# Running maxima of the attention layers formed in PSUM, one weights bank instead of two

### Which function is being tuned?

```python
src, dst = edge_index
# first attention layer (8 heads)
m = jax.nn.leaky_relu(xl[src] + xr[dst] + ee, 0.2)
logits = jnp.einsum('eho,ho->eh', m, att)
lmax = jax.ops.segment_max(logits, dst, num_segments=N)
exl = jnp.exp(logits - lmax[dst])
denom = jax.ops.segment_sum(exl, dst, num_segments=N)
msg = xl[src] * (exl / (denom[dst] + 1e-16))[:, :, None]
out = jax.ops.segment_sum(msg, dst, num_segments=N)
# second and third (4 heads, 1 head)
e = a_src[src] + a_dst[dst]
e = jnp.where(e > 0, e, 0.2 * e)
m = jax.ops.segment_max(e, dst, num_segments=N)
e = jnp.exp(e - m[dst])
# ... then the same sums
```

### Which lines change?

In all three attention layers the forward scan, the backward scan and the maximum with the value carried in work on a PSUM bank (`running_bank`) rather than on the SBUF tile `running`. In the first attention layer that bank is the one of the logits itself, of which there are now two; in the other two it is a bank of its own (4), the leaky operation writes its result back to the bank of the logits, and the last maximum goes to SBUF. The subtraction reads one operand from PSUM. The two banks of transposed weights become one (3). The waits of TensorE that guard these banks are changed with them. What is computed is the same.

```diff
--- before.py
+++ after.py
@@ -1668,7 +1668,6 @@
         starts = tile("starts", [L, GE + 1])
         cont = tile("cont", [L, GE])
         lanes = tile("lanes", [L, GE])
-        running = tile("running", [L, GE])
         weights = tile("weights", [P, 2, TPG, L])
         fend = tile("fend", [L, BATCH])
         carry = tile("carry", [H, 2, BATCH + 1])
@@ -1685,13 +1684,15 @@
             z = tile("z", [P, 2, GE])
             window = tile("window", [W, D + H])
         else:
+            running = tile("running", [L, GE])
             src_cols = tile("src_cols", [P, TPG, L])
             dst_cols = tile("dst_cols", [2 * W, BATCH // 2, L])
 
         term_bank = sb.psum[:, 0, :]
         rows_bank = sb.psum[:, 1, :]
-        lane_bank = [sb.psum[0:L, 2 if full else k, :] for k in range(2)]
-        weights_bank = [sb.psum[:, 3 + k, 0:TPG * L] for k in range(2)]
+        lane_bank = [sb.psum[0:L, 2 + 2 * k if full else k, :] for k in range(2)]
+        running_bank = lane_bank if full else [sb.psum[0:L, 4, :]] * 2
+        weights_bank = sb.psum[:, 3, 0:TPG * L]
         window_bank = sb.psum[0:W, 5, 0:D + H]
         window_T = [sb.psum[:, 6 if full else 5 + k, :] for k in range(2)]
         carry_bank = sb.psum[0:H, 7, 0:BATCH]
@@ -1804,7 +1805,7 @@
                         act.wait_ge(s.weights_T, g.uses(BATCH))
                         if not full and g.back(2 * BATCH).exists():
                             act.wait_ge(s.scattered, g.back(BATCH).times(1))
-                        act.activation(weights[:, q].rearrange("p t l -> p (t l)"), weights_bank[q], ACT.Copy).then_inc(s.weights_out, 1)
+                        act.activation(weights[:, q].rearrange("p t l -> p (t l)"), weights_bank, ACT.Copy).then_inc(s.weights_out, 1)
                     g = t.back(LAG)
                     if g.exists() and full:
                         act.wait_ge(s.weights_out, g.uses(BATCH))
@@ -1865,9 +1866,9 @@
                 def head_logits(g):
                     j = g.slot(BATCH)
                     pe.wait_ge(s.leaky, g.times(1, 1))
-                    if j == 0 and g.back(BATCH).exists():
-                        pe.wait_ge(s.lanes_out, g.back(BATCH).uses(BATCH))
-                    pe.matmul(lane_bank[0], sb.att8[:, j], z[:, g.slot(2)], start=j == 0, stop=j == BATCH - 1).then_inc(s.logits, 1)
+                    if j == 0 and g.back(2 * BATCH).exists():
+                        pe.wait_ge(s.shifted, g.back(2 * BATCH).uses(BATCH))
+                    pe.matmul(lane_bank[g.half()], sb.att8[:, j], z[:, g.slot(2)], start=j == 0, stop=j == BATCH - 1).then_inc(s.logits, 1)
 
                 def dst_logits(g):
                     j = g.slot(BATCH)
@@ -1875,8 +1876,8 @@
                     if g.slot(2) == 0:
                         return
                     pe.wait_ge(s.onehotT[pair(g)], g.uses(8, 16))
-                    if j == 1 and g.back(AROUND + 1).exists():
-                        pe.wait_ge(s.leaky, g.back(AROUND + 1).uses(BATCH))
+                    if j == 1 and g.back(2 * BATCH).exists():
+                        pe.wait_ge(s.shifted, g.back(2 * BATCH).uses(BATCH))
                     settle(pe)
                     pe.matmul(lane_bank[g.half()], dst_cols[:, j // 2], onehotT[:, pair(g)], start=j == 1, stop=False).then_inc(s.edge_term, 2)
 
@@ -1946,10 +1947,10 @@
                     g = t.back(BATCH + 2)
                     if g.closes(0):
                         pe.wait_ge(s.weights_lane, g.uses(BATCH))
-                        wait_past(pe, s.message, g, 1, 1 - BATCH)
+                        wait_past(pe, s.message, g, 1, 0)
                         settle(pe)
                         for b in range(TPG):
-                            last = pe.transpose(weights_bank[g.half()][:, b * L:(b + 1) * L], lanes[:, piece(b)], sb.ident[0:L, 0:L])
+                            last = pe.transpose(weights_bank[:, b * L:(b + 1) * L], lanes[:, piece(b)], sb.ident[0:L, 0:L])
                         last.then_inc(s.weights_T, 1)
                     g = t.back(BATCH + 2)
                     if g.closes(0):
@@ -2008,18 +2009,19 @@
 
                 def running_max(g):
                     n = g.uses(BATCH)
+                    logits, highest = lane_bank[g.half()], running_bank[g.half()]
                     v.wait_ge(s.lanes_out, n)
                     if not full:
-                        v.scalar_tensor_tensor(lanes, lane_bank[g.half()], 0.2, lanes, ALU.mult, ALU.max).then_inc(s.leaky, 1)
+                        v.scalar_tensor_tensor(logits, logits, 0.2, lanes, ALU.mult, ALU.max).then_inc(s.leaky, 1)
                         v.wait_ge(s.leaky, n)
                     v.wait_ge(s.starts_in, g.uses(BATCH, 16))
-                    v.tensor_tensor_scan(running, starts[:, 0:GE], lanes, NEG, ALU.add, ALU.max).then_inc(s.running, 1)
+                    v.tensor_tensor_scan(highest, starts[:, 0:GE], logits, NEG, ALU.add, ALU.max).then_inc(s.running, 1)
                     v.wait_ge(s.running, n)
                     if g.back(BATCH).exists():
                         v.wait_ge(s.carry_psum, g.back(BATCH).uses(BATCH))
-                    v.tensor_scalar(fend, mask, running[:, GE - 1:GE], None, ALU.mult).then_inc(s.fend, 1)
+                    v.tensor_scalar(fend, mask, highest[:, GE - 1:GE], None, ALU.mult).then_inc(s.fend, 1)
                     v.wait_ge(s.fend, n)
-                    v.tensor_tensor_scan(running[:, ::-1], starts[:, GE:0:-1], running[:, ::-1], NEG, ALU.add, ALU.max).then_inc(s.backward, 1)
+                    v.tensor_tensor_scan(highest[:, ::-1], starts[:, GE:0:-1], highest[:, ::-1], NEG, ALU.add, ALU.max).then_inc(s.backward, 1)
 
                 def carry_on(g):
                     q, n = g.half(), g.uses(BATCH)
@@ -2040,12 +2042,13 @@
                     v.wait_ge(s.init, n)
                     v.wait_ge(s.backward, n)
                     v.wait_ge(s.cont_in, g.uses(BATCH, 16))
-                    v.scalar_tensor_tensor(running, cont, init, running, ALU.add, ALU.max).then_inc(s.maxima, 1)
+                    highest = running_bank[g.half()] if full else running
+                    v.scalar_tensor_tensor(highest, cont, init, running_bank[g.half()], ALU.add, ALU.max).then_inc(s.maxima, 1)
                     v.wait_ge(s.maxima, n)
-                    v.tensor_tensor(lanes, lanes, running, ALU.subtract).then_inc(s.shifted, 1)
+                    v.tensor_tensor(lanes, lanes if full else lane_bank[g.half()], highest, ALU.subtract).then_inc(s.shifted, 1)
                     if g.back(BATCH).exists():
                         v.wait_ge(s.factor, g.back(BATCH).uses(BATCH))
-                    v.tensor_scalar(growth, init, running[:, 0:1], 0.0, ALU.subtract, ALU.min).then_inc(s.factor_log, 1)
+                    v.tensor_scalar(growth, init, highest[:, 0:1], 0.0, ALU.subtract, ALU.min).then_inc(s.factor_log, 1)
 
                 def weigh(g):
                     j = g.slot(BATCH)
@@ -2053,7 +2056,7 @@
                     wait_past(v, s.scattered, g, 1, -1 if full else -3)
                     v.tensor_tensor(message[:, g.slot(2 if full else 4), :, 0:D].rearrange("p t (h c) -> p t h c", h=H),
                                     rows[:, g.slot(AROUND), :, 0:D].rearrange("p t (h c) -> p t h c", h=H),
-                                    weights_bank[g.half()].rearrange("p (t l) -> p t l", t=TPG)[:, :, j::BATCH].unsqueeze(3).broadcast_to([P, TPG, H, D // H]),
+                                    weights_bank.rearrange("p (t l) -> p t l", t=TPG)[:, :, j::BATCH].unsqueeze(3).broadcast_to([P, TPG, H, D // H]),
                                     ALU.mult).then_inc(s.message, 1)
 
                 def step(t):
```

### Where does the old version spend its time?

How to read it: one execution, slowest core, us unless ns; L and a number is a source line. 1 busy time by engine, 2 the same in 40 slices (tenths; PEclk the granted TensorE clock), 3 DMA queues, 4 the chain that set the end, 5 groups by cost and what they waited for, 6 DMA issues and landing times. The chain is left out here.

```text
span 6013.2 us, 90405 instructions
## 1 busy us (share of the span) xinstructions
PE 4652.1 (77%) x21959; PEld 3180.0 (53%) x21959; DVE 2694.9 (45%) x8261; ACT 1222.5 (20%) x3182; POOL 4041.0 (67%) x4164
## 2 busy tenths in 40 slices
PE   3788888647777776999999967577777757888877
PEld 2777777535655554444444433355555535555555
DVE  3222222221111113777777745455555545555555
ACT  2111111121111211222322256111111111111111
POOL 2777777447777775777777600677777747777775
PEclk9999999985555555999999967666666666565665
DMA  4333333243443443555555400345444433444443
GB/s 120 105 105 105 104 105 105 70 132 107 114 112 106 116 115 90 165 165 164 165 163 163 145 9 15 98 108 112 107 108 110 111 75 106 109 106 107 109 107 79
DMA packets 561920, 663.90 MB, mean 110 GB/s; under 512 B 197148, under 2 KB 392732, under 8 KB 560781
## 3 DMA queue, kind: packets, MB, share of 16 engines
q1 hardware_dynamic: 428493, 385.34, 21.4%
q0 software_dynamic: 133120, 275.45, 18.8%
HBM read 580.95 MB, written 86.19 MB: 111 GB/s over the span
## 5 line engine op out<-in xcount | busy, mean ns | idle before, releaser
L1781 POOL DMA_INDIRECT soft_rows<-table,sources x2496 | 2463.3, 987 | 1198.8 <-issue 1167.7
L1412 POOL DMA_INDIRECT sum_rows<-table,sources x832 | 785.6, 944 | 373.7 <-issue 370.4
L1078 POOL DMA_INDIRECT term_rows<-table,sources x832 | 791.9, 952 | 354.7 <-issue 354.7
L1912 PE MATMUL psum<-soft_onehot,soft_message 128*128 128x64 f32 x3328 | 648.7, 359 | 94.0 <-DVE soft_message L2054 89.5
L1912 PEld LDWEIGHTS psum<-soft_onehot,soft_message 128*128 128x128 f32 x3328 | 587.0, 266 | 174.8 <-issue 166.3
L1109 PE MATMUL psum<-term_onehot,term_term 128*128 128x64 f32 x1664 | 403.7, 424 | 189.8 <-DVE sums L1161 178.8
L1454 PE MATMUL psum<-sum_onehot,sum_rows 128*128 128x64 f32 x1664 | 361.9, 392 | 219.7 <-DMA sum_rows<-table,sources 214.8
L1109 PEld LDWEIGHTS psum<-term_onehot,term_term 128*128 128x128 f32 x1664 | 370.4, 328 | 243.5 <-issue 243.3
L1454 PEld LDWEIGHTS psum<-sum_onehot,sum_rows 128*128 128x128 f32 x1664 | 344.8, 304 | 275.9 <-issue 271.8
L1155 DVE TENSOR_TENSOR term_term<-psum,term_rows 128x512 f32<-128x512 f32 x208 | 143.9, 692 | 754.5 <-issue 404.1
L1908 PEld LDWEIGHTS psum<-soft_onehot,soft_weights 128*4 128x4 f32 (+1 forms) x3328 | 283.5, 108 | 309.1 <-issue 295.6
(11 more groups left out here) (241 smaller groups left out, 6670.0 us busy)
## 6 DMA issues: line engine op xcount, KB each, us to landing
soft_onehotT<-onehotsT SPq DMA_DIRECT2D x312, 256.0 KB
soft_onehot<-onehots SPq DMA_DIRECT2D x624, 128.0 KB
soft_attrs<-in_ea128T SPq DMA_DIRECT2D x208, 256.0 KB, 2.9
soft_rows<-table,sources POOLq DMA_INDIRECT x2496, 2.7
term_attrs<-in_ea64T SPq DMA_DIRECT2D x208, 128.0 KB
onehots<-term_onehot SPq DMA_DIRECT2D x208, 128.0 KB
sum_onehot<-onehots SPq DMA_DIRECT2D x208, 128.0 KB, 2.4
onehotsT<-sum_flat SPq DMA_DIRECT2D x208, 128.0 KB
```

The costliest lines, as they stand in the source:

```text
L1078: pool.indirect_dma_start(rows[:, k, t, :], None, io.table0[0:NCH * CN], bass.IndirectOffsetOnAxis(sb.sources[:, g * TPG + t:g * TPG + t + ...
L1412: pool.indirect_dma_start(rows[:, k, t, :], None, io.table1[0:NCH * CN], bass.IndirectOffsetOnAxis(sb.sources[:, g * TPG + t:g * TPG + t + ...
L1781: pool.indirect_dma_start(rows[:, k, t, :], None, table[0:NCH * CN], bass.IndirectOffsetOnAxis(sb.sources[:, g * TPG + t:g * TPG + t + 1], ...
L1912: last = pe.matmul(bank[:, 0:W], message[:, g.slot(4), b, :], onehot[:, k, b], start=b == 0, stop=b == TPG - 1)
```

### How long did it take before?

| | |
|---|---|
| median of 3 runs | 6027.32 us (6022.38 to 6031.33) |
| the profiled execution | 6015.58 us, its span 6013.2 us |
| TensorE matmul, busy share of the span | 77% |
| TensorE weight load | 53% |
| VectorE | 45% |
| ScalarE | 20% |
| GpSimd | 67% |
| gathers of the three attention layers (L1781), 2496 | 2463.3 us busy, 987 ns each; idle before them 1198.8 us |
| gathers of the two layers without attention (L1412, L1078), 832 each | 944 and 952 ns each |

### Did it help?

Change in run time: -1.0%.

With the change the kernel takes 5965.61 us in the median (5959.86 to 5968.17), against 6028.3 us for the kernel before beside it: a ratio of 0.9895, with a 95% interval of 0.9882 to 0.9908. The medians differ by 62.7 us.

The account below looks back on a forecast made before the run. GpSimd's row gathers were taken to bound the second and third attention layers. A gain of 53 us there (85% of 63 us) and 6 us in the first attention layer gave 5968 us, range 5920 to 6008 us.

Parts of the forecast that it names:

- The cause: Attention layers: VectorE's long SBUF-only operations hold gathers until they end, 1.17 us against 0.95 us with a PSUM operand.
- The pace: Last two attention layers: GpSimd's gathers set the pace, 1.292 and 1.284 us each against 1.248 us without attention.
- The sum: Last two attention layers: 37 and 26 us of excess gather time, 63 us, of which 85%, 53 us, is gained.
- The first attention layer: There the gathers' excess is 43 us, but TensorE is 94% busy and the leaky operation on z remains: 6 us gained.
- The moved waits and VectorE's load: Changed kernel: moved waits are on events long past; VectorE's work stays about the same, 55% busy, not the pacer.
- The prediction's way to the other side: Scans and subtraction slower in PSUM delay the gather ring's release, gathers' excess has another cause: about 6045 us; slower, chance 0.04.

### Why was the prediction right, and where a step missed?

**The cause.** The time fell from 6028.3 to 5965.61 us because VectorE's long operations with both inputs in SBUF had held up GpSimd's gathers, and gathers set the pace of the second and third attention layers. A gather that started under the backward scan took 1.17 us before and 0.94 us after, with the scan as long as it was (1.21 and 1.22 us). With only the operands put back into SBUF, and the new banks and waits kept, the kernel took 6028.25 us, the time before (ratio 1.0005, 0.9995 to 1.0015). With scans added to a layer without attention, the same scans cost 42.1 us more with both inputs in SBUF than with one in PSUM, and its gathers took 43.3 us longer.

The Trainium skill (SBUF — State Buffer, Who interferes with whom) says that a VectorE instruction with two SBUF inputs contends with a GpSimd instruction that reads SBUF, because the second input comes through a read interface that the two engines share. The trace agrees: 1.17 us under a scan with both inputs in SBUF, 0.94 us with one in PSUM. That the gather reads SBUF at that moment is not seen in the trace.

**The pace (right).** The prediction read from the windows that the last two attention layers run at 1.292 and 1.284 us a gather, and a layer without attention at 1.248 us. They now run at 1.247 and 1.250 us. ScalarE's copy out of the gathered rows waited for them in all 104 batches of these layers, before and after.

**The sum (right in kind, two terms off).** The prediction counted 63 us of gather time in these two layers above that of a layer without attention, and took 85% of it, 53 us, since small operations with both inputs in SBUF stay. The gathers of the two layers, first to last, shrank by 35.2 and 24.5 us, 59.7 us: 95%. The small operations hold almost nothing: what is left above 0.95 us a gather sums to 1.1 and 2.6 us in these layers. So this term was some 6 us too small, and the 6 us given to the first attention layer were too much. The two misses cancel: the total of 59 us came close to the measured 62.7 us (56.3 us between the profiled executions) in part by luck.

**The first attention layer (missed).** The prediction gave it 6 us. It gave none: its gathers became 16 us shorter, but TensorE, 98% busy between 2400 and 3300 us at a granted clock of 1.00 (the 2.4 GHz level), sets its end, and the next layer started at 3776.10 us instead of 3775.55. In that layer 55 gathers still take over 1.0 us, all of them held by the leaky operation on z, which has kept both inputs in SBUF, and that costs nothing either. With the operands of that layer alone put back into SBUF the kernel took 5964.0 us, the changed kernel's time.

**The moved waits and VectorE's load (right for this change).** The prediction held that the new waits come after events long past, and that VectorE, 55% busy, does not set the pace. Banks and waits alone moved the time by less than its interval. But the busy share was a weak argument. Two more scans to a batch in the second and third attention layers, 2.45 us, made the kernel some 75 us slower than the changed one even with an input in PSUM and gathers at 0.95 us. By the second attention layer, 1093.9 us with the change and 1151.0 us with those scans, 57.1 us over 52 batches are 1.1 us a batch, so that the chain of a batch had about 1.3 us of slack there, as an estimate (2.45 - 1.1). Had the PSUM forms been slower by more than that, they would have begun to eat the gain.

**The prediction's way to the other side** (PSUM forms slower, and the gathers' excess of another cause) is refuted in both halves: the scans took 1.22 us against 1.21, and the cause is the one above. The 6045 us named for it were not worked out from any row.

### What carries over to other kernels?

Where GpSimd's gathers set the pace, compare their mean time with the median or with a stage where VectorE is quiet: the excess, times their number, is the price of holds, and the timeline shows which VectorE operation each long gather lies under. One input moved to PSUM takes the hold away even if the output stays in SBUF (gathers took 945 ns in the mean beside added scans of that kind, 997 ns beside those with both inputs in SBUF); it pays only in stages where the gathers are the pacer, and as long as the chain through VectorE does not outgrow its slack, which an engine's busy share doesn't tell.

### What did the runs show of the hardware?

What a gather starts under decides how long it takes. In the attention layers before, 328 gathers began under a VectorE operation of over 0.55 us with both inputs in SBUF and more than 0.25 us of it left, and 318 of them took over 1.0 us. 361 began in the same way under one with an input in PSUM, and none did.

A gather is held at its start, not over its length. Of the 408 gathers over 1.0 us in the attention layers before, 387 began under a long operation with both inputs in SBUF, and they end 0.76 us (median; nearly all 0.75 to 0.83 us) after that operation, whereas an undisturbed gather takes 0.94 us in all. In 461 gathers such an operation started while the gather ran, with none in progress at the gather's start, and the longest of these took 0.95 us. This is why only 14 to 18% of the gathers of an attention layer took over 1.0 us before.

Two scans back to back held a gather only to the end of the first. In the kernel with two more scans to a batch and both inputs in SBUF, with scans from 4235.81 to 4238.27 us, a gather from 4236.03 us took 1.75 us and ended at 4237.78 us, 0.74 us after the middle of the pair; 74 of the 77 gathers that began under the first of a pair with over 0.2 us of it left took over 1.0 us, and the median end is 0.76 us after the first scan. But it is not always so. In the first attention layer of the changed kernel 38 gathers began under a small operation of the carry (0.18 us, both inputs in SBUF), 0.01 to 0.07 us before the leaky operation on z, and these were held to the end of the latter: they took 1.52 us in the median. What decides between the two outcomes, no run tells.

With the two added scans that read an input from PSUM, the second attention layer lost its 57.1 us mostly at its end: the idle time ahead of the next layer's first gather grew from 54.42 to 101.75 us. GpSimd, which runs ahead by up to the 16 groups of the ring, waited for only some 9 us there, in six places in the last seventh of its gathers.
